# Graph network on one core: integer indices in the edge records, earlier record loads, and the source-key comparisons moved to another pass

**Profile.** How to read it: one execution, slowest core, us unless ns; L and a number is a source line. 1 busy time by engine, 2 the same in 40 slices (tenths; PEclk the granted TensorE clock), 3 DMA queues, 4 the chain that set the end, 5 groups by cost and what they waited for, 6 DMA issues and landing times. The chain is left out here.

```text
span 4323.9 us, 84033 instructions
## 1 busy us (share of the span) xinstructions
PE 3012.0 (70%) x17474; PEld 2342.6 (54%) x17474; DVE 3218.5 (74%) x12307; ACT 2239.9 (52%) x5694; POOL 2950.9 (68%) x2650
## 2 busy tenths in 40 slices
PE   5488873555555489967777499999997777554342
PEld 4377762222222267755666388888886555333231
DVE  7799986777777668857777488888886788665554
ACT  7577761111111156667777466666664444354544
POOL 5344446777777657747777587777775666477777
PEclk9799995555555589989999799999999999765555
DMA  5299984333333279943343244444443999632231
GB/s 96 84 302 309 308 275 106 86 87 96 92 92 98 56 234 283 284 101 84 84 91 87 73 145 156 151 155 152 153 154 112 258 273 275 163 73 65 67 68 55
DMA packets 780735, 635.93 MB, mean 147 GB/s; under 512 B 309152, under 2 KB 589983, under 8 KB 780628
## 3 DMA queue, kind: packets, MB, share of 16 engines
q1 hardware_dynamic: 705364, 499.14, 40.4%
q0 software_dynamic: 75264, 135.68, 12.1%
HBM read 356.51 MB, written 288.47 MB: 149 GB/s over the span
## 5 line engine op out<-in xcount | busy, mean ns | idle before, releaser
L1365 POOL DMA_INDIRECT F_got<-t_att,F_index x392 | 457.6, 1167 | 143.1 <-issue 118.0
L686 POOL DMA_INDIRECT t_by_dst<-A_prec,A_place x196 | 197.6, 1008 | 279.6 <-DVE A_prec L655 247.7
L1209 PE MATMUL C_psO<-k_w,C_r 128*128 128x128 f32 x3136 | 366.2, 275 | 0.0
L1209 PEld LDWEIGHTS C_psO<-k_w,C_r 128*128 128x128 f32 x3136 | 358.1, 192 | 0.0
L1392 POOL DMA_INDIRECT G_got<-t_x,G_index x196 | 240.9, 1229 | 144.5 <-DVE G_index L1275 97.9
L1365 POOL DMA_INDIRECT J_got<-t_x,J_index x196 | 221.7, 1131 | 108.0 <-issue 57.0
L673 POOL DMA_INDIRECT C_prec<-t_ptr,C_pindex x196 | 230.2, 1174 | 81.2 <-issue 53.5
L1374 POOL DMA_INDIRECT t_sum_dst<-F_rows,F_goal x196 | 228.3, 1165 | 69.1 <-issue 54.9
L1365 POOL DMA_INDIRECT F_got<-t_x,F_index x196 | 205.9, 1051 | 92.2 <-issue 48.2
L1408 PE MATMUL J_psK<-k_ident,J_rec 128*128 128x128 f32 x196 | 51.4, 415 | 298.3 <-ACT J_kr L1431 280.4
L2037 PE MATMUL F_psV<-k_ident,F_v 128*8 128x128 f32 x196 | 49.5, 407 | 296.6 <-DVE F_m L1959 258.5
(11 more groups left out here) (330 smaller groups left out, 11036.3 us busy)
## 6 DMA issues: line engine op xcount, KB each, us to landing
t_att<-A_o SPq DMA_DIRECT2D x98, 288.0 KB
t_x<-B_xo SPq DMA_DIRECT2D x98, 260.0 KB, 3.2
C_x<-t_x SPq DMA_DIRECT2D x98, 260.0 KB, 2.7
t_x<-C_xo SPq DMA_DIRECT2D x98, 260.0 KB, 2.7
t_x<-C_xp SPq DMA_DIRECT2D x98, 260.0 KB, 2.1
G_xd<-t_x SPq DMA_DIRECT2D x98, 260.0 KB, 5.1
A_x<-in_x SPq DMA_DIRECT2D x98, 256.0 KB
t_gat<-A_o SPq DMA_DIRECT2D x98, 256.0 KB
```

Source lines behind the costliest of these rows:

```text
L686: self.nc.gpsimd.indirect_dma_start(self.table, bass.IndirectOffsetOnAxis(ap=self.place[:, m, j:j + 1], axis=0), self.rec[:, m, j, :], Non ...
L1209: last = nc.tensor.matmul(psO[:, j * P:(j + 1) * P], r[:, b, k, j * P:(j + 1) * P], w["w2"][:, k, :], start=(k == 0), stop=(k == 3))
L1365: nc.gpsimd.indirect_dma_start(self.got[k][:, m, j, :], None, x, bass.IndirectOffsetOnAxis(ap=self.index[:, m, k, j:j + 1], axis=0), bound ...
```

**Starting point.**

| | before |
|---|---|
| median of 3 runs | 4310.83 us (4309.75 to 4316.53) |
| profiled execution, its own time | 4325.84 us |
| span of the profile | 4323.9 us |
| busy: TensorE, VectorE, ScalarE, GpSimd | 3012.0, 3218.5, 2239.9, 2950.9 us |
| attention pass, first gather to last | 658.3 to 1459.3 us |
| message pass, first gather to last | 1872.3 to 2402.1 us |
| factor pass, first gather to last | 3348.6 to 3713.5 us |
| graph pass, first gather to last | 3757.3 to 4245.0 us, last scatter at 4311.9 |

**Computes.**

```python
h = relu(layernorm(x)); x = x + attention(h, edges)             # softmax over edges into dst, 8 heads
h = relu(layernorm(x))                                          # layer 1
e = mish(h[src] + edge_attr @ W_e + b_e)
x = x + relu(cat((1+eps)*h + segment_sum(e, dst), g) @ W1 + b1) @ W2 + b2
h = relu(layernorm(x))                                          # layer 2, factor graph
m = relu(cat(h[src], factors[dst]) @ Wm + bm)
x = x + h + relu(cat(h, segment_sum(m, src)) @ Wc + bc)
h = relu(layernorm(x))                                          # layer 3
agg = segment_sum(edge_weight * (h @ weight)[dst], src)
x = x + layernorm(elu(agg + bias)) * gamma + beta
```

**Modification.**

- The two record tables hold integer indices as raw words. A record in destination order is now (dst as float, src as integer, dst as integer, 0); one in source order is (src as float, src as integer, pointer as integer, weight). The casts to `index` in all four edge passes are gone: the gathers take their offsets from the record itself.
- Record loads of group g wait for the gathers of group g-4 to have landed, since these read the record buffer. They no longer wait for the cast; the target rows are computed at lag 1 into `aim` and copied to the scatter's buffer later.
- The factor pass no longer loads `nxt`, which it does not use. Its stores stand two lags later in SyncE's list.
- `Ranks` moves, with its broadcast load of 512 keys per group, from the attention pass (lag 1) to the message pass (lag 2).

```diff
 class Edges(Phase):
-    def __init__(..., out=D, turned=True):
+    def __init__(..., out=D, turned=True, follows=True):
+        self.per = 32 if follows else 16
     def load(self, sp, users):
         def stage(g, q, m):
+            reused(sp, self.gathered[m], q * 16 * SLOTS * sum(f is not None for f in self.fields))
+            self.apart(sp)
             for s in users:
                 done(sp, s, g, 4)
             sp.dma_start(self.rec[:, m], ...).then_inc(self.loaded[m], 16)
-            sp.dma_start(self.nxt[:, m], ...).then_inc(self.loaded[m], 16)
+            if self.per == 32:
+                sp.dma_start(self.nxt[:, m], ...).then_inc(self.loaded[m], 16)
-    def indices(self, dve):
-        def stage(g, q, m):
-            dve.wait_ge(self.loaded[m], q * 32 + 32)
-            reused(dve, self.gathered[m], ...)
-            for k, field in enumerate(self.fields):
-                if field is not None:
-                    last = self.nc.vector.tensor_copy(self.index[:, m, k], self.rec[:, m, :, field])
-            last.then_inc(self.s_idx, 1)
         def gather(g, q, m):
-            done(pool, self.s_idx, g)
+            pool.wait_ge(self.loaded[m], (q + 1) * self.per)
...
-    bass.IndirectOffsetOnAxis(ap=self.index[:, m, k, j:j + 1], axis=0),
+    bass.IndirectOffsetOnAxis(ap=self.rec[:, m, j, self.fields[k]:self.fields[k] + 1].bitcast(I32), axis=0),
# message pass
-    pipelined(sp, [(ph.load(sp, [ph.s_idx, ph.s_goal, ph.s_k]), 0), (second, 0), (pl.load(sp), 0)], GROUPS, 4)
+    pipelined(sp, [(ph.load(sp, [ph.s_aim, ph.s_k]), 0), (second, 0), (pl.load(sp), 0), (rk.load(sp), 0)], GROUPS, 4)
-    pipelined(dve, [(ph.indices(dve), 0), ..., (ph.goals(dve), 3), (pl.keep(dve), 3), (pl.hots(dve), 1)], GROUPS, 4)
+    pipelined(dve, [..., (ph.settle(dve, ph.aim, ph.s_aim), 3), (ph.aims(dve, ph.s_goal), 1), (pl.keep(dve, rk), 3), (rk.ranks(dve), 2), (pl.hots(dve), 1)], GROUPS, 4)
# factor pass
-    pipelined(sp, [(ph.load(sp, [ph.s_idx, ph.s_k]), 0), (second, 0), (load_dense, 0), (store_dense, 3), (store, 7), (keep, 8)], GROUPS, 4)
+    pipelined(sp, [(ph.load(sp, [ph.s_k]), 0), (second, 0), (load_dense, 0), (store_dense, 5), (store, 9), (keep, 10)], GROUPS, 4)
# graph pass
-    (ph.settle(dve, ph.held, ph.s_held), 10), (ph.hold(dve), 7), (ph.aims(dve, ph.s_held), 3)
+    (ph.settle(dve, ph.held, ph.s_held), 9), (ph.hold(dve), 5), (ph.aims(dve, ph.s_held), 1)
# attention pass
-    pipelined(dve, [(ph.indices(dve), 0), ..., (ph.goals(dve), 3), (scan, 4), (rk.ranks(dve), 1)], GROUPS, 4)
+    pipelined(dve, [..., (ph.settle(dve, ph.aim, ph.s_aim), 3), (ph.aims(dve, ph.s_goal), 1), (scan, 4)], GROUPS, 4)
```

More of the change, by code:

```diff
@@ L56, in tables, with dram @@
 def tables(nc):
-    def dram(name, rows, cols):
-        return nc.dram_tensor(name, (rows, cols), F32).ap()
+    def dram(name, rows, cols, dt=F32):
+        return nc.dram_tensor(name, (rows, cols), dt).ap()
     return {
@@ L226, in count_keys @@
         node, jump, has, high = (ph.sb(n, shape) for n, shape in (("node", [P, 2, LO]), ("jump", [P, 2, LO]), ("has", [P, 2, LO]), ("high", [P, 2])))
-        pointed = ph.sem("pointed")
+        pointed, whole = ph.sem("pointed"), ph.sb("whole", [P, 2, LO], I32)
         keyed, loaded, folded, wvec, step, below, raised = (ph.sem(n) for n in ("keyed", "loaded", "folded", "wvec", "step", "below", "raised"))
@@ L271, in _ @@
             sp.wait_ge(pointed, 6)
-            sp.dma_start(t["ptr"].rearrange("(h p l) o -> p h (l o)", h=2, p=P), jump[:, :, :]).then_inc(cleared, 16)
+            sp.dma_start(t["ptr"].rearrange("(h p l) o -> p h (l o)", h=2, p=P), whole[:, :, :]).then_inc(cleared, 16)
             sp.wait_ge(cleared, 2 * 16 * 2 + 16)
@@ L292, in _ @@
             for k in range(2):
-                nc.vector.tensor_copy(s["rec"][:, :, k], ints[:, k, :])
+                nc.vector.tensor_copy(s["rec"][:, k, :, 0], ints[:, k, :])
+                nc.vector.tensor_copy(s["rec"][:, k, :, 1].bitcast(I32), ints[:, 0, :])
                 nc.vector.tensor_copy(s["key"][:, k, 0, :], ints[:, k, :])
@@ L296, in _ @@
                 last = nc.vector.tensor_scalar(parts[:, k, 1, :], ints[:, k, :], LO - 1, None, ALU.bitwise_and)
+            nc.vector.tensor_copy(s["rec"][:, 1, :, 2].bitcast(I32), ints[:, 1, :])
+            nc.vector.memset(s["rec"][:, 1, :, 3], 0.0)
             last.then_inc(vec, 1)
@@ L343, in _ @@
             dve.wait_ge(pointed, 4)
-            nc.vector.tensor_tensor(jump[:, :, :], jump[:, :, :], node[:, :, :], ALU.add).then_inc(pointed, 2)
+            nc.vector.tensor_tensor(whole[:, :, :], jump[:, :, :], node[:, :, :], ALU.add).then_inc(pointed, 2)
             dve.wait_ge(loaded, 16 * len(loads))
@@ L539, in picks, with keep @@
         return stage
-    def keep(self, dve):
+    def keep(self, dve, ranks):
         def stage(g, q, m):
             done(dve, self.s_pick, g * self.n + self.n - 1)
+            done(dve, ranks.s_rank, g)
             self.nc.vector.tensor_tensor(self.s["place"][:, bass.ds(g * self.n, self.n)], self.s["before"][:, bass.ds(g * self.n, self.n)],
@@ L628, with __init__ @@
 class Spread:
-    def __init__(self, ph, w, s, table, rows, pointers=None, places=None, ranks=None):
+    def __init__(self, ph, w, s, k, table, rows, pointers=None, places=None, ranks=None):
         self.ph, self.nc, self.s, self.table, self.rows, self.pointers, self.places, self.ranks = ph, ph.nc, s, table, rows, pointers, places, ranks
+        self.k = k
         self.rec, self.place = ph.sb("prec", [P, 4, PAIR, REC + D]), ph.sb("place", [P, 4, PAIR], I32)
@@ L672, in stage @@
             for j in range(PAIR):
-                self.nc.gpsimd.indirect_dma_start(self.rec[:, m, j, 2:3], None, self.pointers,
+                self.nc.gpsimd.indirect_dma_start(self.rec[:, m, j, 2:3].bitcast(I32), None, self.pointers,
                                                   bass.IndirectOffsetOnAxis(ap=self.index[:, m, j:j + 1], axis=0),
@@ L740, in attention_inputs @@
         pl, rk = Places(ph, w, a, t, s, 1, PAIR), Ranks(ph, a, s, 1, PAIR)
-        sc = Spread(ph, w, s, t["by_dst"], a["edge_attr"], places=pl, ranks=rk)
+        sc = Spread(ph, w, s, 1, t["by_dst"], a["edge_attr"], places=pl, ranks=rk)
         block = new_block(nc, c, ph.all)
@@ L1004, in mlp @@
         up2 = ph.sem("up2")
-        sc = Spread(ph, w, s, t["by_src"], t["factors"], pointers=t["ptr"])
+        sc = Spread(ph, w, s, 0, t["by_src"], t["factors"], pointers=t["ptr"])
         block = new_block(nc, c, ph.all)
@@ L1230, with __init__ @@
 class Edges(Phase):
-    def __init__(self, nc, ctx, w, name, table, key, first, second, widths, out=D, turned=True):
+    def __init__(self, nc, ctx, w, name, table, key, first, second, widths, out=D, turned=True, follows=True):
         super().__init__(nc, ctx, name)
-        self.table, self.key, self.fields = table, key, (first, second)
+        self.table, self.key, self.fields, self.per = table, key, (first, second), 32 if follows else 16
         self.rec, self.nxt = self.sb("rec", [P, 4, SLOTS, 4]), self.sb("nxt", [P, 4, SLOTS])
-        self.index, self.goal = self.sb("index", [P, 4, 2, SLOTS], I32), self.sb("goal", [P, 4, SLOTS], I32)
+        self.goal = self.sb("goal", [P, 4, SLOTS], I32)
         self.same, self.aim, self.held = self.sb("same", [P, 4, SLOTS]), self.sb("aim", [P, 4, SLOTS]), self.sb("held", [P, 4, SLOTS])
@@ L1245, in __init__ @@
         self.own, self.init, self.zeroed = self.sem("own"), self.sem("init"), self.sem("zeroed")
-        self.s_idx, self.s_goal, self.s_k, self.s_kr, self.s_flag, self.s_msg, self.s_scan, self.s_back, self.s_rows, self.s_aim, self.s_held = self.step(
-            "idx", "goal", "k", "kr", "flag", "msg", "scan", "back", "rows", "aim", "held")
+        self.s_goal, self.s_k, self.s_kr, self.s_flag, self.s_msg, self.s_scan, self.s_back, self.s_rows, self.s_aim, self.s_held = self.step(
+            "goal", "k", "kr", "flag", "msg", "scan", "back", "rows", "aim", "held")
     def load(self, sp, users):
         def stage(g, q, m):
+            reused(sp, self.gathered[m], q * 16 * SLOTS * sum(f is not None for f in self.fields))
+            self.apart(sp)
             for s in users:
@@ L1254, in stage @@
             sp.dma_start(self.rec[:, m], self.table[bass.ds(g * BLK, BLK), 0:REC].rearrange("(j p) f -> p j f", p=P)).then_inc(self.loaded[m], 16)
-            sp.dma_start(self.nxt[:, m], self.table[bass.ds(g * BLK + 1, BLK), self.key:self.key + 1].rearrange("(j p) f -> p (j f)", p=P),
-                         allow_slow_non_contiguous=True).then_inc(self.loaded[m], 16)
+            if self.per == 32:
+                sp.dma_start(self.nxt[:, m], self.table[bass.ds(g * BLK + 1, BLK), self.key:self.key + 1].rearrange("(j p) f -> p (j f)", p=P),
+                             allow_slow_non_contiguous=True).then_inc(self.loaded[m], 16)
         return stage
@@ L1265, in zero @@
         return stage
-    def indices(self, dve):
```

(36 more changed lines are left out.)

12 lines of the change are left out of this document (6 added, 6 removed).

**Outcome.** New time over old: 0.9837, so faster.

| | before | after |
|---|---|---|
| median | 4311.75 us (4309.75 to 4316.53, 4 runs) | 4242.57 us (4240.85 to 4243.28, 4 runs) |
| ratio | | 0.9837, 95% interval 0.9824 to 0.9849 |
| profiled execution, span | 4323.9 us | 4240.5 us |

The account below looks back on a forecast made before the run. GpSimd's indirect DMAs were taken to bound three of four edge passes. Gains of 8 (attention), 3 (graph), 2 (stage starts) and 30 us (factor), less 8 (message), made 35 us less: 4276 us, range 4235 to 4306.

Parts of the forecast that it names:

- The change leaves the number of indirect DMAs alone, so work taken off VectorE is worth little: Attention and graph passes: GpSimd's indirect DMAs bound them and their count stays, so gains are only 8 and 3 us.
- The message pass pays 8 us for the ranking: Message pass: ranking adds about 2.4 us of VectorE work a group, leaving little room for waits; 8 us added.
- the 10.3 of 11.1 forecast: Message pass: with ranking VectorE is busy near 10.3 us of an 11.1 us group, just under GpSimd.
- the slower case with 74 us: Message pass: VectorE becomes the limit, 74 us more, factor pass gives back 30, 4350 us; slower by over 0.2%: chance 0.10.
- Dropping the following key's load gives 0.6 us in each of 49 groups of the factor pass, 30 us: Factor pass: 512 fewer packets a group and earlier loads that take their wait out of VectorE's list save 30 us.
- the 0.4 to 1.1 us taken: Factor pass: saving per group from the 512 dropped packets, 1.1 us at the queue's mean of 35 ns, less for one-word packets.
- Earlier loads and casts are worth 3 us in the graph pass: Graph pass: bound by GpSimd's indirect DMAs, so dropped casts and earlier loads are worth little, 3 us.

**Why the gain was twice the forecast.**

**The main cause.** The largest single gain, 36 of the 83 us between the profiled spans, is in the attention pass, and it is GpSimd's gathers getting shorter, not waits going away. A gather takes 1.01 us, but when it begins under a VectorE instruction that reads two tensors from SBUF, or just ahead of an unbroken row of them, it is held and ends about 0.9 us after they have ended. The ranking (of source keys inside a group of 512 edges) is four such instructions a group, and the two widest, 0.60 and 0.73 us, met a gather 43 times in 49 groups. With the ranking put back into the attention pass alone, the gathers went from 429.1 to 459.6 us (457.6 in the kernel before) and the pass from 841.2 to 874.9 us (877.2 before). With 1.86 us a group of plain additions in its place, two inputs each, the gathers took 518.1 us and the pass 931.8; with 1.84 us of one-input statistics the gathers took 429.7 us and the pass 842.0. The Trainium skill says in GPSIMD Engine Reference, Key points, that GpSimd shares its SBUF interfaces with VectorE and contends with instructions that have two SBUF inputs. The trace agrees, and gives what it costs here, 0.6 us for one instruction met and 1.9 us for a row of three.

**"The change leaves the number of indirect DMAs alone, so work taken off VectorE is worth little": the step that failed.** The count and the 0.3 us of issue between two of them were read rightly, and GpSimd was rightly named as the bound. But the forecast took the length of one as fixed, and gave the attention pass 8 us where it gained 36, and the graph pass 3 us where it gained 21. The sign that it was not fixed stood in the trace of the kernel before: a mean of 1167 ns against a median of 1011 for the attention gathers, with a longest of 2403. The measured 4242.6 us lie near the fast end of the forecast's range, 4235 to 4306: the range was wide enough for two misses on the side of the gain that no term or rival of the forecast named.

**"The message pass pays 8 us for the ranking": right in sign, and small because two larger amounts cancel.** The pass went from 598.5 to 603.1 us. With the ranking taken out of the changed kernel it took 588.6 us, so the ranking costs 14.5 us there, and the rest of the change gives 10 us back; with late loads and the index copy restored beside the ranking, the pass took 600.1 us, so that rest helps only while the ranking is elsewhere. The forecast charged the ranking for VectorE's time. But 7.9 of the 14.5 us are again held gathers (206.0 to 213.9 us): in the trace of the kernel after, 43 gathers of this pass end 0.88 to 0.89 us after a ranking instruction and are 9.0 us over 1.01 us each in sum. VectorE reached 87% of the stretch, 9.9 us a group of 11.3, not the 10.3 of 11.1 forecast (the count of DMAs gives 11.3 before the change as well). So it did not become the limit, and the slower case with 74 us did not come; that case adds up to 4355 us and not the 4350 stated (4311 + 74 - 30).

**The whole move of the ranking** is worth 0.0038 of the time, 16 us, by the ratios of whole kernels, and 19 us by the lengths of the two passes: 34 us won where VectorE has gaps, 14.5 us paid where it has few.

**"Dropping the following key's load gives 0.6 us in each of 49 groups of the factor pass, 30 us": right in sum, in part by luck.** The pass gained 29.9 us. With the load alone put back it took 17.5 us more, 0.36 us a group, just below the 0.4 to 1.1 us taken. Spread over 16 engines that is 11 ns for each of the 25,088 packets of one word (17.5 us x 16 / 25,088) where the queue's mean was 35 ns. The Trainium skill, in DMA: Bandwidth & Descriptors, section Why small descriptors are slow (HBM only), names a fixed overhead for each packet; the run shows the price of these packets in a pass with full queues, and not its parts. Late loads and the index copy together gave back 4 us in this pass, and the stores at their old place alone nothing. The remaining 8 us were not tried apart: in the kernel before, the cast also waited for the key load, 41.8 us, and no run put all three back. That the pass's gathers got 29.2 us shorter is no cause, though the number is close to the 29.9: with the index copy put back alone they took 240.1 us again and the pass 378.8 us, the same as without the copy, since here GpSimd is not the bound.

**"Earlier loads and casts are worth 3 us in the graph pass": wrong by seven times.** Neither part alone explains its 21.4 us. The index copy put back on VectorE alone cost nothing (the pass took 538.5 us with it, 545.2 without). The target rows made, held and settled late again, and with them late record loads, alone cost 12.1 us. Both together cost 18.5 us: the copy stands at the head of VectorE's list, and with late loads VectorE stood there 81.0 us for the key load, as it did 88.1 us before, against 5.5 us with early loads. GpSimd lost no more time by it: its gathers waited 49.6 us for the copy, and 48.7 us for the key load in the kernel after. What changed is when VectorE's two-input instructions ran: of the 18.5 us, 13.6 are longer gathers and scatters, and of the 21.4 us gained 15.9 are shorter ones. The traces show the meetings. Scatters that ended 0.84 to 0.89 us after VectorE's product of gathered rows and edge weights number 24 in the kernel before, for 8.1 us, 3 after the change, for 0.7 us, 1 with the copy alone, 18 with the late lags alone and 20 with both. So most of this gain is again the shared SBUF access, through the phase of the two engines. No run moved the phase by itself.

**The account.** By ratios to the kernel before, the ranking put back costs 0.0038, the key load put back 0.0045, late loads with the index copy 0.0055; in sum 0.0138 of the 0.0163 gained, each known to about 0.002. The rest is within that, or lies in how the parts meet.

**What to carry to other kernels.**

When GpSimd's indirect DMAs bound a stage, look at the spread of their lengths and not only their count: a mean far above the median says that something holds them, and the time line shows which VectorE instruction ended 0.9 us before the long ones did. Move two-input VectorE work to a stage where GpSimd has slack, or give it one SBUF input, before counting its busy time. First make sure that GpSimd bounds the stage: in the factor pass gathers 28 us longer cost nothing. A tiny instruction at the head of an engine's list that waits for a just-in-time load shifts all the work behind it. Here the copy added nothing to the graph pass when the load came a step or two earlier, and with late loads the two cost 18.5 us.

**What the runs showed of the hardware.**

- An indirect DMA of 128 rows takes GpSimd 1.01 us as a gather and 0.97 us as a scatter, plus 0.30 us between two. Begun just ahead of three two-input additions it took 2.94 us; the hold lasts over a row of such instructions with no gap between them, so 1.86 us of VectorE work cost the bound engine 1.9 us in 44 of 49 groups, counted in the trace of the pass.
- A held gather ends a fixed time after what holds it: 0.88 to 0.93 us after the end of the two-input instruction, in all 99 gathers over 1.2 us of the attention pass before, and 0.88 to 0.90 us after the third addition in the 47 that the additions held.
- A hold can end between two such instructions. In the message pass after the change 35 gathers ended 0.88 to 0.89 us after the first, second or third ranking instruction, while the next one ran. One of them, with the third and fourth instruction:

```profile
1979.83 1.26 POOL L1349 DMA_INDIRECT F_got<-t_x,F_rec  x1 [0.30 <-issue]
...
1979.59 0.61 DVE L624 SCALAR_TENSOR_TENSOR F_rscr<-F_krow,k_key,k_tri 128x384 bf16<-128x384 int32 x1
1980.13 0.08 DVE L624 DVE_READ_ACCUMULATOR F_rscr<-F_krow,k_key,k_tri  x1
1980.13 0.75 DVE L624 SCALAR_TENSOR_TENSOR F_rscr<-F_krow,k_key,k_tri 128x512 bf16<-128x512 int32 x1
```

- The start of the gather matters. In the time line of the kernel before, the gather at 906.51 us began under a scan whose second input, `F_psM`, is in PSUM, where the matmuls' results lie; ranking instructions of 0.31, 0.47 and 0.60 us came up while it ran, and it took 1.01 us; 44 gathers of the pass began under that scan, and none was longer. Yet the gather at 917.62 us in the kernel with the additions began 0.19 us ahead of them and was held. The ranking instructions have a read of their accumulator between them and the additions have nothing. That fits where the holds end, but no run took the read out, and why a gather just ahead of the first addition is held stays open.
- One-input statistics of the same length held nothing: 49 gathers began under them and all stayed at 1.01 us.
